# Attention on one core: scores and row-maximum units share one ring of six PSUM banks, in issue order, with units dealt unevenly

## The chip, the cores and the metric

One Trainium2 (trn2) chip, one of its cores. The metric is the device time of one execution in microseconds. The kernel before took 4117.5, 4120.7 and 4122.4 us in three runs, a median of 4120.7 us. All stages below lie inside that one execution.

## What is computed

Two layers on `x` of shape (2, 2048, 512). The first is a cumulative-mean attention with a two-layer feed-forward; the change does not touch it. The second is a transformer block with adaptive layer norm:

```python
q, k, v = split(h @ w_qkv + b_qkv)            # 16 heads of 32; rotary on q and k, first 32 columns
scores = einsum('bqhd,bkhd->bhqk', qh, kh) / sqrt(32)
scores = scores + transpose(rel_table[_rel_bucket(n)], (2, 0, 1))[None]
attn = softmax(scores, axis=-1)               # over 2048 keys
ctxv = einsum('bhqk,bkhd->bqhd', attn, vh)
x = x + g_msa * (ctxv @ w_out + b_out)
...                                           # layer norm, MLP with tanh-gelu
```

Everything is float32. The relative bias changes only within a band around the diagonal; beyond it it is one of two constants per head.

## The kernel before, in words

`layers` runs the stages one behind the other: preparation, first layer, QKV projection, `attention`, context projection, MLP. Only `attention` changes. It works on 16 pairs of heads (2 batches x 8), each with 2048 queries and 2048 keys.

**The row maximum comes first.** For a pair, `unit(n, u, e)` (128 of them, UNITS) multiplies 128 queries with 512 keys on PE (L1109, one matmul into a PSUM bank), and DVE reduces the bank to its row maximum: by TENSOR_REDUCE (L1231), or, where the 512 keys touch the bias band, by a custom operation that adds the band first (L1227, 44 of 128 units). When the 128 units of a pair are through, `maxima` (L1236 to L1245, four small DVE operations) makes the negated maximum and its two float32r parts, and eight DMAs of SP put them into two rows of `q`. So every score matmul of that pair has its row maximum taken off by the contraction itself.

**Then the scores, transposed.** A pair has 64 steps (STEP) of two heads (a = 0, 1): `scores` multiplies 128 keys with 512 queries (L1115, one matmul into a bank). On 22 of the 64 steps, those where `segment(t)` is not empty, the key tile touches the band, and DVE adds the band to 128, 256 or 384 columns of the bank (L1252). ACT takes the exponential from the bank to an SBUF ring of eight steps (L1194).

**Products and sums.** Per two steps `product` (L1125) multiplies the four exponentials with values: four matmuls into four groups of 32 partitions of bank 6, each issued by the hardware as two passes, so eight matmul records. GpSimd adds the exponentials of two steps (L1293). Per four steps `total` (L1135) multiplies those sums with ones into bank 7, eight matmul records again. After every 16 steps ACT copies bank 6 to SBUF (`take_products`, L1178) and bank 7 (`take_sums`, L1183), and SP stores both; the next product waits for the first copy (`av_taken`), the next total for the second (`sum_taken`).

**The order on PE is written out** in `pair(n, u)`. In step t it is score 0, unit, score 1, unit: two units per step, those of the next pair (in the last eight steps, EARLY, those of the pair after the next). After the step's four matmuls: at t = 1 the last product and at t = 2 the last total of the pair before; at every odd t from 3 the product of steps t-3 and t-2; at every t with t % 4 == 2 from 6 the total of steps t-6 to t-3.

**The banks.** Scores turn over banks 0 to 2 and wait for the exponential three scores before (`exp_done`); units turn over banks 3 to 5 and wait for the maximum three units before (`unit_max`). 128 units of pair 0 and 16 of pair 1 run ahead of everything, with no scores beside them. The last pair has no units beside it. The pairs 1 to 15 are run as a loop of three pairs per turn (four turns on PE and ACT) and the rest written out; DVE has its own loop.

Of the kernel before, what the change touches and what calls it, by code (L numbers as in the profile page):

```python
# [6 lines left out]
ALU = mybir.AluOpType  # L7
# [936 lines left out]
def attention(nc, g):  # L944
# [7 lines left out]
    with ctx:  # L952
# [12 lines left out]
        PER = UNITS // STEP  # L965
        EARLY = 8
        LOOPS = (PAIRS - 2) // SETS
        RB = 3
# [26 lines left out]
        st = lambda u, t, a: ps[:, (u * 2 * STEP + 2 * t + a) % RB, :]  # L995
        s1 = lambda u, e: ps[:, RB + (u * UNITS + e) % RB, :]
# [21 lines left out]
        E0, A0, Q0, U0 = RB - 1, RING // 2 - 1, ADDED // 2 - 1, RB - 1  # L1018
# [16 lines left out]
        def units_of(n, u, t):  # L1035

            ahead, at = (1, t + EARLY) if t < STEP - EARLY else (2, t + EARLY - STEP)
# [65 lines left out]
        def _(pe):  # L1103
            def unit(n, u, e):
                a, qt, kc = e // (QB * NCH), e // NCH % QB, e % NCH
                if e == 0:
                    pe.wait_ge(qk_in[u], (n // SETS) * 160 + 160 + START)
                pe.wait_ge(unit_max, n * UNITS + (e - RB + 1 + U0) + START)
                pe.matmul(s1(u, e), q[0:MROW, u, a, qt * P:(qt + 1) * P], k[0:MROW, u, a, kc * CH:(kc + 1) * CH],  # L1109
                          start=True, stop=True).then_inc(unit_mm, 1)  # L1110

            def scores(n, u, t, a):
                qc, kt = t // QB, t % QB
                pe.wait_ge(exp_done, n * (2 * STEP) + (2 * t + a - RB + 1 + E0) + START)
                pe.matmul(st(u, t, a), k[:, u, a, kt * P:(kt + 1) * P], q[:, u, a, qc * CH:(qc + 1) * CH],  # L1115
                          start=True, stop=True).then_inc(st_mm, 1)

            def product(n, u, d):
                qc, kd = d // QD, d % QD
                pe.wait_ge(exp_done, n * (2 * STEP) + (4 * d + 4 + E0) + START)  # L1120
                if kd == 0:
                    pe.wait_ge(av_taken, n * NQC + qc + START)
                for i in range(4):
# [5 lines left out]
            def total(n, f):  # L1129
                qc, kf = f // QQ, f % QQ  # L1130
                pe.wait_ge(added, n * DUOS + (2 * f + 2 + A0) + START)
                if kf == 0:
                    pe.wait_ge(sum_taken, n * NQC + qc + START)
                for i in range(4):
# [4 lines left out]
            def pair(n, u):  # L1139
                begun = not isinstance(n, int) or n > 0  # L1140
                pe.wait_ge(m_in, n * 128 + 128 + START)
                for t in range(STEP):
                    units = units_of(n, u, t)
                    for a in range(2):
                        scores(n, u, t, a)
                        if units:
                            unit(*units[a])
                    if t == 1 and begun:
                        product(n - 1, (u - 1) % SETS, DUOS - 1)
                    if t == 2 and begun:  # L1150
                        total(n - 1, QUADS - 1)
                    if t % 2 == 1 and t >= 3:
                        product(n, u, (t - 3) // 2)
                    if t % 4 == 2 and t >= 6:
                        total(n, (t - 6) // 4)
# [4 lines left out]
            for e in range(UNITS):  # L1160
                unit(0, 0, e)
            for e in range(PER * EARLY):
                unit(1, 1, e)
# [10 lines left out]
        def _(act):  # L1174
            def take_products(n, qc):
                act.wait_ge(av_mm, n * DUOS + ((qc + 1) * QD + A0) + START)
                act.wait_ge(cx_out[qc % 2], n * (32 * (NQC // 2)) + 32 * (qc // 2) + START)
                act.activation(cx[:, qc % 2, :], av, ACT.Copy).then_inc(av_taken, 1)  # L1178

            def take_sums(n, qc):  # L1180
                act.wait_ge(sum_mm, n * QUADS + ((qc + 1) * QQ + Q0) + START)
                act.wait_ge(sx_out[qc % 2], n * (64 * (NQC // 2)) + 64 * (qc // 2) + START)
                act.activation(sx[:, qc % 2, :], sums, ACT.Copy).then_inc(sum_taken, 1)  # L1183

            def pair(n, u):
                for t in range(STEP):
                    for a in range(2):
                        act.wait_ge(st_mm, n * (2 * STEP) + (2 * t + a + 1) + START)
                        if segment(t):
                            act.wait_ge(band_added, n * n_adds + (ADDS[t] + a + 1) + START)  # L1190
# [3 lines left out]
                        act.activation(pe_ring[:, t % RING, a, :], st(u, t, a), ACT.Exp).then_inc(exp_done, 1)  # L1194
# [7 lines left out]
                    if t - 1 in TAKE_AT:  # L1202
                        take_sums(n, TAKE_AT[t - 1])
# [12 lines left out]
        def _(dve):  # L1216
            def unit(n, u, e):
# [4 lines left out]
                dve.wait_ge(unit_mm, n * UNITS + (e + 1) + START)  # L1222
                if 4 * kc <= qt + 1 and 4 * kc + 3 >= qt - 1:
                    at = PAD + kc * CH - (qt - 1) * P
                    dve.wait_ge(unit_max, n * UNITS + (e - 1 + U0) + START)
                    dve.sem_inc(held, 1)
                    dve.tensor_tensor_reduce(out=trash[:, e % 2, :], in0=s1(u, e), in1=wide[:, u, a, at:at + CH],  # L1227
                                             scale=1.0, scalar=-3.0e38, op0=ALU.add, op1=ALU.max,
                                             accum_out=out).then_inc(unit_max, 1)
                else:  # L1230
                    dve.tensor_reduce(out, s1(u, e), AX.X, ALU.max).then_inc(unit_max, 1)  # L1231
# [15 lines left out]
            def add_band(n, u, t, a):  # L1247
                lo, hi = segment(t)
                qc, kt = t // QB, t % QB
                bank = st(u, t, a)[:, (lo - 4 * qc) * P:(hi + 1 - 4 * qc) * P]  # L1250
                dve.wait_ge(st_mm, n * (2 * STEP) + (2 * t + a + 1) + START)
                dve.tensor_tensor(bank, bank, wt[:, u, a, (lo - kt + 1) * P:(hi - kt + 2) * P],  # L1252
# [704 lines left out]
```

## Time and profile before

| | |
|---|---|
| median of 3 runs | 4120.7 us (4117.5 to 4122.4) |
| the profiled execution | 4120.69 us, of it span 4118.9 us |
| mean granted TensorE clock over the span | 0.952 |
| DVE busy | 2366.2 us, 57% |
| ACT busy | 1540.5 us, 37% |
| GpSimd busy | 1978.2 us, 48% |
| units (L1109) on PE | from 1115.6 us to 3049.3 us |
| scores (L1115) on PE | from 1203.7 us to 3160.3 us |

Times in rows are from the span's start. A matmul row gives the start and the modelled duration; matmuls overlap in the pipeline, so what one costs PE is the distance from its start to the next start, not its duration. "[0.63 <-ACT cx L1178]" behind a row is the idle time of the engine ahead of it and who ended it.

### The profile page before, as it was taken

To read this page: it belongs to the slowest core of one execution; us is meant where nothing else is said; L and a number is where in the kernel's file an instruction comes from. 1 tells how busy PE (TensorE), PEld (TensorE's weight loads), DVE (VectorE), ACT (ScalarE), POOL (GpSimd) and SP (SyncE) were. 2 spreads that over 40 slices of the span, in tenths; PEclk is the share of its full clock that TensorE was granted. 3 is DMA by queue.
4 is the path that set the end of the run, shared out by engine and by line. 5 is a ranking of instruction groups with operands and counts; after the bars stand their busy time and mean duration, and the time that the engine had idled before them with its cause. 6 is when DMAs were issued, how large, how long until landed. Compare 5 with 4: busy or idle time off the path is not lost. (4 is left out here: it accounts for less than half of the span.)

```text
span 4118.9 us, 62117 instructions
## 1 busy us (share of the span) xinstructions
PE 3733.3 (91%) x17724; PEld 2220.5 (54%) x17724; DVE 2366.2 (57%) x4632; ACT 1540.5 (37%) x2628; POOL 1978.2 (48%) x977
## 2 busy tenths in 40 slices
PE   6889999499699999999999999999996659999998
PEld 3677777377444444444434444444432448888887
DVE  3344534344498787777777777778851852222222
ACT  2111111122016565555656555656665111111111
POOL 1343443343216666565656666666665543333333
PEclk8899999799769999999999999999998889999999
DMA  6432231445620222211222212222001951000000
GB/s 228 130 113 70 70 108 46 147 169 196 181 61 12 58 58 61 58 39 28 60 58 58 61 23 45 60 58 58 12 9 58 317 179 42 31 31 31 31 31 31
DMA packets 178959, 320.84 MB, mean 78 GB/s; under 512 B 53795, under 2 KB 70339, under 8 KB 168775
## 3 DMA queue, kind: packets, MB, share of 16 engines
q1 hardware_dynamic: 170437, 311.39, 26.3%
q10 hardware_dynamic: 8256, 6.29, 0.6%
q8 instruction: 119, 1.95, 0.2%
q14 instruction: 147, 1.20, 0.1%
HBM read 219.44 MB, written 103.95 MB: 79 GB/s over the span
## 5 line engine op out<-in xcount | busy, mean ns | idle before, releaser
L1293 POOL TENSOR_TENSOR probs<-probs 128x1024 f32<-128x1024 f32 x512 | 1221.0, 2385 | 868.2 <-ACT probs L1194 868.2
L1194 ACT ACTIVATE probs<-ps 128x512 f32<-128x512 f32 x2048 | 1127.0, 598 | 768.6 <-PE ps L1115 473.2
L1231 DVE TENSOR_REDUCE mx<-ps 128x1 f32<-128x512 f32 x1344 | 886.4, 685 | 183.2 <-PE ps L1109 183.2
L1115 PE MATMUL ps<-q,k 128*128 128x512 f32 x2048 | 898.4, 444 | 39.1 <-ACT probs L1194 29.9
L1109 PE MATMUL ps<-k,q 126*128 126x512 f32 x2048 | 847.3, 427 | 52.2 <-DMA v<-v_d 32.0
L1115 PEld LDWEIGHTS ps<-q,k 128*128 128x128 f32 x2048 | 382.2, 188 | 811.3 <-ACT probs L1194 688.1
L1227 DVE CUSTOM_DVE_ANT_0 trash<-ps,wide 128x512 f32<-128x512 f32 x704 | 475.1, 687 | 157.5 <-PE ps L1109 130.1
L1125 PE MATMUL ps<-probs,v 128*32 128x512 f32 x4096 | 548.9, 608 | 7.3 <-ACT cx L1178 6.8
L1109 PEld LDWEIGHTS ps<-k,q 126*128 126x128 f32 x2048 | 403.8, 197 | 150.4 <-DVE mx L1227 47.6
L1801 POOL TENSOR_TENSOR u_lo<-u,u_hi 128x512 fp32r<-128x512 f32 x128 | 176.0, 1377 | 447.9 <-DVE u_hi L1751 447.9
L1252 DVE TENSOR_TENSOR ps<-ps,wt 128x256 f32<-128x256 f32 (+2 forms) x704 | 306.4, 439 | 138.3 <-PE ps L1115 136.8
L1751 DVE CAST u_hi<-u 128x512 fp32r<-128x512 f32 x128 | 55.7, 440 | 510.0 <-ACT u L1696 510.0
L1696 ACT ACTIVATE u<-ps,b 128x512 f32<-128x512 f32 x128 | 88.4, 690 | 530.4 <-PE ps L59 514.6
L1135 PE MATMUL ps<-probs,ones 128*32 128x512 f32 x2048 | 272.7, 605 | 1.4 <-POOL probs L1293 1.4
L57 PE MATMUL ps<-h_hi,w_hi 128*128 128x512 f32 x512 | 201.3, 393 | 5.4 <-POOL h_lo L1796 4.9
L57 PE MATMUL ps<-w_hi,u_hi 128*128 128x512 f32 x512 | 200.7, 392 | 2.9 <-POOL u_lo L1801 2.9
L59 PE MATMUL ps<-h_hi,w_lo 128*128 128x512 f32 x512 | 200.2, 391 | 0.0
L58 PE MATMUL ps<-h_lo,w_hi 128*128 128x512 f32 x512 | 200.2, 391 | 0.0
L59 PE MATMUL ps<-w_hi,u_lo 128*128 128x512 f32 x512 | 199.3, 389 | 0.0
L58 PE MATMUL ps<-w_lo,u_hi 128*128 128x512 f32 x512 | 199.2, 389 | 0.0
L654 POOL TENSOR_TENSOR a_lo<-attn,a_hi 128x512 fp32r<-128x512 f32 x64 | 82.3, 1291 | 225.1 <-ACT a_hi L548 225.0
L1125 PEld LDWEIGHTS ps<-probs,v 128*32 128x32 f32 x4096 | 80.8, 108 | 189.6 <-issue 100.4
(213 smaller groups left out, 4817.8 us busy)
## 6 DMA issues: line engine op xcount, KB each, us to landing
rb<-ratio_d SPq DMA_DIRECT2D x128, 128.0 KB, 4.4
q<-q_hi_d SPq DMA_DIRECT2D x32, 512.0 KB, 8.2
k<-k_hi_d SPq DMA_DIRECT2D x32, 512.0 KB, 10.7
ctx_t_d<-cx SPq DMA_DIRECT2D x128, 128.0 KB, 2.3
x<-x_d SPq DMA_DIRECT2D x16, 1024.0 KB, 5.6
xk<-in_x_t SPq DMA_DIRECT2D x8, 1024.0 KB, 11.4
xt<-in_x_chunks SPq DMA_DIRECT2D x8, 1024.0 KB, 7.9
y<-in_x_tiles SPq DMA_DIRECT2D x8, 1024.0 KB, 5.5
```

What stands on the lines that cost most here:

```text
L57: pe.matmul(out, w_hi, x_hi, start=start, stop=False)
L58: pe.matmul(out, w_hi, x_lo, start=False, stop=False)
L59: return pe.matmul(out, w_lo, x_hi, start=False, stop=stop)
L1109: pe.matmul(s1(u, e), q[0:MROW, u, a, qt * P:(qt + 1) * P], k[0:MROW, u, a, kc * CH:(kc + 1) * CH], start=True, stop=True).then_inc(unit_m ...
L1115: pe.matmul(st(u, t, a), k[:, u, a, kt * P:(kt + 1) * P], q[:, u, a, qc * CH:(qc + 1) * CH], start=True, stop=True).then_inc(st_mm, 1)
L1125: mm = pe.matmul(av[HD * i:HD * i + HD, :], v[:, u, t % QB, HD * a:HD * a + HD], pe_ring[:, t % RING, a, :], start=kd == 0, stop=kd == QD - 1)
L1135: mm = pe.matmul(sums[HD * i:HD * i + HD, :], ones[:, :], pp[:, (2 * f + i // 2) % ADDED, i % 2, :], start=kf == 0, stop=kf == QQ - 1)
L1194: act.activation(pe_ring[:, t % RING, a, :], st(u, t, a), ACT.Exp).then_inc(exp_done, 1)
L1227: dve.tensor_tensor_reduce(out=trash[:, e % 2, :], in0=s1(u, e), in1=wide[:, u, a, at:at + CH], scale=1.0, scalar=-3.0e38, op0=ALU.add, op ...
L1231: dve.tensor_reduce(out, s1(u, e), AX.X, ALU.max).then_inc(unit_max, 1)
L1252: dve.tensor_tensor(bank, bank, wt[:, u, a, (lo - kt + 1) * P:(hi - kt + 2) * P], ALU.add).then_inc(band_added, 1)
L1293: pool.tensor_tensor(pp[:, d % ADDED, :, :], pe_ring[:, 2 * d % RING, :, :], pe_ring[:, (2 * d + 1) % RING, :, :], ALU.add).then_inc(added, 1)
```

## The change

- `st` and `s1` go. There are six banks (BANKS) in one ring for scores and units alike, used in the order in which PE issues them (`turns`, `bank`). The i-th user waits for what emptied the bank of the user six places before it: an exponential if that was a score, a maximum if it was a unit (`bank_free`).
- Two units in every step become one in each of the 22 band steps and two or three in the 42 others (`COUNT`: 22 of them get three); 128 per pair as before. A step's order is score, unit, score, remaining units (`users`). Ahead of pair 0 stand 128 + 12 units instead of 128 + 16.
- `total` moves one step back, to t % 4 == 3 from t = 7, and to t = 3 for the last one of the pair before: it now stands directly behind a product. ACT's copy of the sums moves from one step behind that of the products to two steps behind.
- Waits change places: of several waits ahead of an instruction the one expected to come last is now last, and ACT drops the wait for the score matmul where it waits for the band anyway.

```diff
-        RB = 3
+        BANKS = 6
...
-        st = lambda u, t, a: ps[:, (u * 2 * STEP + 2 * t + a) % RB, :]
-        s1 = lambda u, e: ps[:, RB + (u * UNITS + e) % RB, :]
...
-        def units_of(n, u, t):
+        COUNT = [1 if segment(t) else 2 for t in range(STEP)]
+        plain = [t for t in range(STEP) if not segment(t)]
+        for i in range(UNITS - sum(COUNT)):
+            COUNT[plain[i * len(plain) // (UNITS - sum(1 if segment(t) else 2 for t in range(STEP)))]] += 1
+        LATE = sum(COUNT[STEP - EARLY:])
+        FIRST = [LATE + sum(COUNT[:t]) for t in range(STEP - EARLY)] + [sum(COUNT[STEP - EARLY:t]) for t in range(STEP - EARLY, STEP)]
+
+        def users(n, t):
+
+            ahead = 1 if t < STEP - EARLY else 2
+            units = [("unit", ahead, FIRST[t] + i) for i in range(COUNT[t])]
             if isinstance(n, int) and n + ahead >= PAIRS:
-                return []
-            return [(n + ahead, (u + ahead) % SETS, PER * at + i) for i in range(PER)]
+                units = []
+            between = min(max(len(units) - 1, 0), 1)
+            return [("score", t, 0)] + units[:between] + [("score", t, 1)] + units[between:]
...
+            def bank_free(n, i):
+                if i >= BANKS:
+                    m, user = n, turns(n)[i - BANKS][1]
+                elif isinstance(n, int) and n == 0:
+                    m, user = 0, ("unit", 1, LATE - BANKS + i)
+                else:
+                    m, user = n - 1, turns(n - 1 if isinstance(n, int) else n)[i - BANKS][1]
+                if user[0] == "score":
+                    pe.wait_ge(exp_done, m * (2 * STEP) + (2 * user[1] + user[2] + 1 + E0) + START)
+                else:
+                    pe.wait_ge(unit_max, m * UNITS + (user[1] * UNITS + user[2] + 1 + U0) + START)
...
                 for t in range(STEP):
-                    units = units_of(n, u, t)
-                    for a in range(2):
-                        scores(n, u, t, a)
-                        if units:
-                            unit(*units[a])
+                    for kind, x, y in users(n, t):
+                        if kind == "unit" and y == 0:
+                            pe.wait_ge(qk_in[(u + x) % SETS], (n + x) // SETS * 160 + 160 + START)
+                        bank_free(n, i)
+                        if kind == "score":
+                            scores(n, u, x, y, bank(n, u, i))
+                        else:
+                            unit(n + x, (u + x) % SETS, y, bank(n, u, i))
+                        i += 1
                     if t == 1 and begun:
                         product(n - 1, (u - 1) % SETS, DUOS - 1)
-                    if t == 2 and begun:
-                        total(n - 1, QUADS - 1)
                     if t % 2 == 1 and t >= 3:
                         product(n, u, (t - 3) // 2)
-                    if t % 4 == 2 and t >= 6:
-                        total(n, (t - 6) // 4)
+                    if t == 3 and begun:
+                        total(n - 1, QUADS - 1)
+                    if t % 4 == 3 and t >= 7:
+                        total(n, (t - 7) // 4)
...
                     if t == 2 and begun:
                         take_products(n - 1, NQC - 1)
-                    if t == 3 and begun:
+                    if t == 4 and begun:
                         take_sums(n - 1, NQC - 1)
```

## Rows read from the trace of the kernel before

**Rows 1.** The page: PE over the span, and the granted clock in 40 slices.

```profile
PE 3733.3 (91%) x17724; PEld 2220.5 (54%) x17724; DVE 2366.2 (57%) x4632; ACT 1540.5 (37%) x2628; POOL 1978.2 (48%) x977
PEclk8899999799769999999999999999998889999999
```

**Rows 2.** Windows: columns as in the first row; opening, pair 2, pair 9, last pair.

```profile
core 0: us, PE busy (x) PEld busy (x) DVE busy (x) ACT busy (x) POOL busy (x), PEclk, DMA share, GB/s
1115.00:1203.00 88.00, 86.03 (x143) 41.05 (x143) 85.94 (x194) 0.00 (x0) 0.00 (x0) 0.50 0.27 58
...
1449.80:1573.40 123.60, 120.15 (x644) 50.92 (x640) 98.40 (x222) 74.42 (x137) 76.39 (x32) 1.00 0.24 51
2325.10:2452.30 127.20, 120.00 (x645) 50.95 (x641) 99.37 (x223) 75.16 (x138) 77.84 (x33) 1.00 0.23 50
3063.00:3161.40 98.40, 91.35 (x516) 28.05 (x512) 17.57 (x44) 71.84 (x136) 76.09 (x32) 1.00 0.05 12
```

**Rows 3.** Timeline of PE, steps without a band: start us, us, engine line operation.

```profile
2301.01 0.50 PE L1115 MATMUL ps<-q,k 128*128 128x512 f32 x1
2301.34 0.40 PE L1109 MATMUL ps<-k,q 126*128 126x512 f32 x1
...
2302.74 0.39 PE L1109 MATMUL ps<-k,q 126*128 126x512 f32 x1
2303.06 1.07 PE L1125 MATMUL ps<-probs,v 128*32 128x512 f32 x8
2304.05 0.50 PE L1115 MATMUL ps<-q,k 128*128 128x512 f32 x1
...
2305.18 1.06 PE L1135 MATMUL ps<-probs,ones 128*32 128x512 f32 x8
2306.18 0.50 PE L1115 MATMUL ps<-q,k 128*128 128x512 f32 x1
```

**Rows 4.** Line 1125 within one product: duration ns min/median/max.

```profile
L1125 PE MATMUL ps<-probs,v x8: 592/604/617, 2300.0 to 2300.5; 128*32 128x512 f32 x8
```

**Rows 5.** Groups by line, 1203 to 3040 us: busy us, mean ns, idle before.

```profile
L1227 DVE CUSTOM_DVE_ANT_0 trash<-ps,wide 128x512 f32<-128x512 f32 x654 | 441.9, 687 | 142.7 <-PE ps L1109 130.1 <-issue 6.2
L1115 PEld LDWEIGHTS ps<-q,k 128*128 128x128 f32 x1894 | 357.2, 189 | 746.0 <-ACT probs L1194 629.1 <-issue 67.2
```

**Rows 6.** Timeline of DVE and ACT beside Rows 3.

```profile
2301.74 2.06 ACT L1194 ACTIVATE probs<-ps 128x512 f32<-128x512 f32 x4 [0.76 <-PE ps L1115]
2301.78 1.89 DVE L1231 TENSOR_REDUCE mx<-ps 128x1 f32<-128x512 f32 x3 [0.69 <-PE ps L1109]
```

**Rows 7.** Timeline where a pair begins (steps 1 to 3), PE, DVE and ACT.

```profile
2203.76 0.50 PE L1115 MATMUL ps<-q,k 128*128 128x512 f32 x1 [0.39 <-ACT probs L1194]
...
2204.43 1.06 PE L1125 MATMUL ps<-probs,v 128*32 128x512 f32 x8
...
2205.59 0.56 DVE L1252 TENSOR_TENSOR ps<-ps,wt 128x384 f32<-128x384 f32 x1
...
2206.06 0.68 DVE L1231 TENSOR_REDUCE mx<-ps 128x1 f32<-128x512 f32 x1
...
2208.80 0.59 ACT L1178 ACTIVATE cx<-ps 128x512 f32<-128x512 f32 x1
...
2209.45 1.07 PE L1125 MATMUL ps<-probs,v 128*32 128x512 f32 x8 [0.63 <-ACT cx L1178]
```

**Rows 8.** Timeline around the maxima of a pair (steps 55 to 57).

```profile
2308.32 0.09 DVE L1227 DVE_READ_ACCUMULATOR2_ANT mx<- 128x1 f32 x1
...
2310.84 0.69 DVE L1227 CUSTOM_DVE_ANT_0 trash<-ps,wide 128x512 f32<-128x512 f32 x1 [0.31 <-issue]
...
2311.59 0.50 PE L1109 MATMUL ps<-k,q 126*128 126x512 f32 x1 [1.36 <-DVE mx L1227]
```

**Rows 9.** Timeline where PE's loop of three pairs turns.

```profile
2077.58 0.49 PE L1115 MATMUL ps<-q,k 128*128 128x512 f32 x1 [2.60 <-issue]
...
2079.43 0.79 PE L1115 MATMUL ps<-q,k 128*128 128x512 f32 x1
```

More of the change, by code:

```diff
@@ L1033, in attention, with turns, bank @@
             n_adds += 2 if segment(t) else 0
-        def units_of(n, u, t):
-            ahead, at = (1, t + EARLY) if t < STEP - EARLY else (2, t + EARLY - STEP)
-            if isinstance(n, int) and n + ahead >= PAIRS:
-                return []
-            return [(n + ahead, (u + ahead) % SETS, PER * at + i) for i in range(PER)]
+        COUNT = [1 if segment(t) else 2 for t in range(STEP)]
[7 more added lines that the diff above has]
+            units = [("unit", ahead, FIRST[t] + i) for i in range(COUNT[t])]
+            if isinstance(n, int) and n + ahead >= PAIRS:
+                units = []
+            between = min(max(len(units) - 1, 0), 1)
+            return [("score", t, 0)] + units[:between] + [("score", t, 1)] + units[between:]
+        def turns(n):
+            return [(t, user) for t in range(STEP) for user in users(n, t)]
+        FULL = len(turns(None))
+        OPENING = UNITS + LATE
+        def bank(n, u, i):
+            before = OPENING + u * FULL if not isinstance(n, int) else OPENING + sum(len(turns(m)) for m in range(n))
+            return ps[:, (before + i) % BANKS, :]
         TAKE_AT = {(c + 1) * QB + 2: c for c in range(NQC - 1)}
@@ L1159, in _ @@
             pe.wait_ge(const_done, 9 + START)
[L1160 to L1163, printed above, removed]
+            pe.wait_ge(qk_in[0], 160 + START)
+            for e in range(OPENING):
+                if e == UNITS:
+                    pe.wait_ge(qk_in[1], 160 + START)
+                if e >= BANKS:
+                    pe.wait_ge(unit_max, e - BANKS + 1 + U0 + START)
+                unit(e // UNITS, e // UNITS, e % UNITS, ps[:, e % BANKS, :])
             pair(0, 0)
@@ L1216, in _, with unit @@
         def _(dve):
-            def unit(n, u, e):
+            def unit(n, u, e, scores):
                 a, qt, kc = e // (QB * NCH), e // NCH % QB, e % NCH
@@ L1230, in unit @@
                 else:
[L1231 removed]
+                    dve.wait_ge(unit_mm, n * UNITS + (e + 1) + START)
+                    dve.tensor_reduce(out, scores, AX.X, ALU.max).then_inc(unit_max, 1)
             def maxima(n):
@@ L1274, in _ @@
             dve.wait_ge(const_done, 9 + START)
-            for e in range(UNITS):
-                unit(0, 0, e)
-            maxima(0)
-            for e in range(PER * EARLY):
-                unit(1, 1, e)
+            for e in range(OPENING):
+                unit(e // UNITS, e // UNITS, e % UNITS, ps[:, e % BANKS, :])
+                if e == UNITS - 1:
+                    maxima(0)
             with dve.Fori(0, LOOPS) as i:
```

66 lines of the change are left out of this document (31 added, 35 removed).

## Prediction, made before the change was run

> **What bounds the kernel now.** I read the page first: PE is busy 91% of the span [rows 1], and the attention stage takes half the span, from the first unit at 1115 us to the last score at 3160 us. The chain of waits follows only the end of the program (the MLP) and says nothing of this stage. Next the windows, cut at the starts of pairs: an ordinary pair takes 123.6 us, in which PE shows 120.2 us of matmul, DVE 98.4, ACT 74.4 and GpSimd 76.4, at full clock [rows 2]. Busy PE is no proof, since its matmuls overlap, so third comes PE's timeline, for the distance from start to start [rows 3]. Six distances from the unit at 2301.34 to the one at 2302.74 make 1.40 us: 0.233 us for a 512-column matmul. The first score after a product is followed 0.33 us later (0.10 too much), the product starts 0.32 us after the last unit (0.09 too much), and the next score 0.99 us after the product's start. Two steps with one product come to 3.04 us (2301.01 to 2304.05), one step with a total 2.13 us (2304.05 to 2306.18), and the one after it, with a product, as much. So four steps cost PE 3.04 + 2.13 + 2.14 = 7.31 us when nothing is late, and a pair 16 x 7.31 = 117.0 us. The pair takes 123.6, so **6.6 us per pair are waits, and 117 us are PE's own work**. What can be won is in both parts. The largest sum against the score's weight load is ACT's exponentials, 629 us over 15 pairs [rows 5], but most of it is the 0.8 us behind each product, which PE would spend in the product anyway.
>
> **Totals behind products.** A product is eight records in two passes. They span 1.07 us while one lasts 0.604 us [rows 3, 4], so the second pass starts 0.46 us after the first, and two passes take 0.91 us. What follows a product today is a full-width score, 0.99 us after its start, with another 0.10 us until the pipeline runs again, and 0.09 us were lost ahead of it. A total directly behind a product is the same form, four groups of 32 columns, and should start 0.91 us after it, where the second pass ends. Then a total costs 0.91 instead of 0.99 + 0.10 + 0.09 = 1.18, nearly 0.30 us less with rounding; four steps come to 2 x 3.05 + 0.91 = 7.01 us. The total's data are one step older than before, so GpSimd's additions (76 us of 123) cannot make it wait. Per pair 16 x 7.01 = 112.2 us, a gain of 4.8 us. A run of nothing but 512-column matmuls shows none of these seams; they belong to the change between full width and 32-column groups.
>
> The Trainium skill says the same in "TensorEngine Tiling (Array Packing)", Key Properties: a change of tiling mode drains TensorE. By that rule alone the joined pair of operations saves one drain in three; the 0.10 and 0.09 us in the rows are its price here, and the sum above goes by them.
>
> **Uneven units.** DVE's TENSOR_REDUCE comes every 0.61 to 0.63 us (three in 1.89 us, [rows 6]); a unit in the band keeps it 0.69 us and a little more [rows 5]; a 384-column band addition holds it 0.47 us (2205.59 to 2206.06, [rows 7]). A band step today is two units and two additions, up to 2 x 0.62 + 2 x 0.47 = 2.2 us of DVE against 1.83 us of PE: DVE falls behind, and PE waits for exponentials behind it (0.39 us in rows 7 on one score, with more of the same on the steps around). Afterwards it is 0.62 + 0.94 = 1.56 us of DVE; PE then has three matmuls per step, and two steps with a product cost 3.04 - 2 x 0.233 = 2.57 us, with a total as well 3.48. DVE's 3.1 us for two such steps are over in the one and under in the other: about 0.4 us late in each of four short stretches of 384-column steps, 1.6 us per pair. In the other steps there are two or three units: five per two steps are 3.1 to 3.3 us of DVE against 3.04 + 0.23 = 3.28 us of PE, or 4.19 with a total. That is close, and I put 0.15 us on each of some eleven short stretches, 1.7 us.
>
> **One ring of six.** When scores and units alternate, as today, "three scores ago" and "three units ago" are both six matmuls ago. The distance in matmuls does not grow. What the one ring does is to keep it at six where the mixture changes: at least 0.33 + 5 x 0.233 = 1.50 us after a product. Against this stand 0.73 us from a score to its exponential and about 0.5 to 0.6 more for the exponential, and 0.44 us from a unit to DVE plus 0.61 [rows 3, 6]: 1.3 and 1.1 us, both inside. The last pair has scores only: today a score there waits for the third before it, later for the sixth. It takes 98.4 us, or 6.15 us per four steps [rows 2]; without waits two steps would take 3.04 - 4 x 0.233 = 2.11, four with the joined total 5.13, so 82 us, and with 2 us of waits 84.4. GpSimd needs 76 us there and ACT 72, so neither takes over. This gives 14 us.
>
> **What stays late.** At t = 3 of each pair the first product waits for ACT's copy of bank 6. From the product at 2204.43, scores come at 2205.43, the additions at 2205.6 and (behind one unit) 2206.7, the exponentials at 2206.2 and 2207.3, the copy done at about 2208.4; PE, with six matmuls only, is there at 2207.0. That is 1.4 us, where today it was 0.63 [rows 7], as a total lay between. The joined total helps nothing in this one place. At t = 19 the same copy may cost 0.35 us. Around the maxima DVE takes no unit from 2308.4 to 2310.8, and a unit on PE waits 1.36 us [rows 8]; later the last unit lies ahead of a product and a total together, so part is covered: 1.2 us. Together 1.4 + 0.35 + 1.6 + 1.7 + 1.2 = 6.25 us, about as much as the waits today. A pair then takes 112.2 + 6.3 = 118.5, 5.0 us less than 123.5.
>
> **What is nearly free.** At three turns of PE's loop it stands idle for 2.60 us, and matmuls then last 0.79 us instead of 0.50 [rows 9], so that pair takes 127.2 [rows 2]; nothing in the change shortens that. The reordered waits are checks of 0.1 us or less on ACT, DVE and GpSimd, none of which bounds; bounds -1 to +1 us in all, I take 0. Each matmul keeps one wait, as before. Ahead of pair 0, 140 units replace 144 and DVE takes 0.60 us for one (85.9 us for 143, [rows 2]): 2.4 us, of which the landing of the maxima leaves 1.
>
> **Sum.** 15 pairs x 5.0 + 14 + 1 = 90 us. The profiled execution took 4120.69 us (span 4118.9), the same as the median of 4120.7, so no shift: **4031 us**. For the bounds, waits per pair of 2.5 us give 15 x 8.8 + 16 = 148 us, so 3973; of 10 us, 15 x 1.3 + 12 = 31, so 4089.
>
> **Rivals.**
> (a) *The ring and the deal remove nearly all waits*, 2.5 us per pair left: 3973 us. For it: DVE and PE would be even in both kinds of step. Against: the copy at t = 3 and the maxima are untouched. Chance 0.13.
> (b) *The seam gains nothing*, or the same sum is eaten by waits: a total costs 1.18 us wherever it stands. Then a pair takes 117.0 + 6.3 = 123.3 and only the last pair gains, 98.4 - 89: 15 x 0.2 + 9 + 1 = 13 us, 4107 us. Against: two passes of one product, back to back, are 0.46 us apart. Chance 0.12.
> (c) *DVE becomes the bound in the steps with three units, and it is slower.* The place is score, unit, score, unit, unit: the second of two neighbouring units comes free one service of 0.605 us later. It decides if the time from a unit's issue to its bank's return passes 1.50 us in every window between products and is not covered by the product itself; then 32 x 0.605 = 19.4 us per pair, 112.2 + 19.4 = 131.6, +8.1 each: 4120.7 + 15 x 8.1 - 14 = 4228 us. Against: DVE has 98.4 us of work per pair and a 2.4 us gap, 101 of 112. Chance 0.11.
> (d) *The clock falls at each pair's start.* PE stood 2.60 us, and the granted clock went down behind it; it stood 1.36 us at the maxima and stayed at 1.00 over the pair [rows 2, 8, 9]. If the 1.4 us at t = 3 grows to the first kind, each pair pays what the turn pays beyond its idle time, 127.2 - 123.5 - 2.6 = 1.1 to 1.9 us: 12 x 1.9 = 23 us, 4054 us. The Trainium skill has a case of this kind in "TensorE: Matmul & The Clock Gate", A second HAM failure mode: small idle times between groups of matmuls, from turning through PSUM banks, made the clock go up and down. Chance 0.06.
>
> **How the numbers follow.** Forecast 0.58, (a) 0.13, (b) 0.12, (c) 0.11, (d) 0.06. The range takes in the forecast with its bounds, (a), (d) and (b): 3970 to 4110. A measurement of this kernel tells 0.2% (8 us) from no change. Faster by more: the forecast, (a), (d) and half or more of (b), 0.83 with a little taken off for the unknown, 0.81; within 0.2%: 0.07; slower: 0.12.
>
> **What would show it.** In the changed profile: a total's start 0.91 us behind a product's start (a step right), or 0.99 and more (b). The distance between the first scores of two ordinary pairs: 118.5. The wait of the product at t = 3 for ACT's copy, 1.4 us; a unit's wait behind the maxima near 1.2; the last pair near 84 us. Weight loads of units waiting for DVE more than 5 us per pair would speak for (c), a granted clock below 1.00 in ordinary pairs for (d). I would be wrong most simply if DVE's queue, at 90% of the shorter pair, does not recover within the long stretches.

## Result and profile after

The changed kernel takes **3986.7 us**, the median of 6 runs (3983.3 to 3991.8), beside 4119.1 us for the kernel before in as many: a ratio of **0.9678, 95% interval 0.9667 to 0.9689**. The forecast was 4031. The gain is 132 us where 90 were worked out.

The page of the changed kernel, PE and the granted clock, answers to [rows 1]:

```profile
PE 3622.1 (91%) x17724; PEld 2269.8 (57%) x17724; DVE 2333.3 (59%) x4632; ACT 1502.7 (38%) x2628; POOL 1978.1 (50%) x977
PEclk8899999799959999999999999999997889999999
```

As many matmuls as before, and PE's share of the span is the same 91%: the share does not show that anything was won. The windows, again cut at the first scores of pairs, do: pair 2, pair 9 (a turn of PE's loop lies in it) and the last pair, to hold against [rows 2].

```profile
1427.80:1543.30 115.50, 113.55 (x642) 54.44 (x641) 96.01 (x220) 72.12 (x136) 76.39 (x32) 1.00 0.25 54
...
2244.00:2364.30 120.30, 115.82 (x642) 54.58 (x641) 96.12 (x220) 72.11 (x136) 78.67 (x33) 0.99 0.24 52
2938.30:3024.70 86.40, 81.03 (x508) 30.39 (x510) 16.70 (x44) 68.28 (x134) 74.42 (x33) 1.00 0.06 13
```

An ordinary pair takes 115.5 us instead of 123.6. The two profiled executions can be cut at the first unit, the first score, the first score of the last pair and the last total. The stage begins 5.2 us earlier (1110.5 against 1115.7 us), which is not of the change: the first unit comes anywhere from 1110.5 to 1116.9 us in the profiles of this study. The opening is 1.9 us shorter. The pairs 0 to 14 take 1741.3 us instead of 1859.3 (118 less, 7.9 each), the last pair to its last total 90.9 instead of 102.1 (11.2 less). What follows takes 958.0 us instead of 953.8 (4.1 more), again not of the change: it varies from 950 to 962 us in these profiles. Together that is 132.1 us, the difference of the spans.

PE's timeline in steps without a band (start us, us), against [rows 3]:

```profile
2154.04 0.50 PE L1141 MATMUL ps<-q,k 128*128 128x512 f32 x1
2154.38 0.40 PE L1136 MATMUL ps<-k,q 126*128 126x512 f32 x1
...
2156.01 0.40 PE L1136 MATMUL ps<-k,q 126*128 126x512 f32 x1
2156.34 1.06 PE L1151 MATMUL ps<-probs,v 128*32 128x512 f32 x8
2157.23 1.04 PE L1161 MATMUL ps<-probs,ones 128*32 128x512 f32 x8
2158.20 0.50 PE L1141 MATMUL ps<-q,k 128*128 128x512 f32 x1
```

The total starts 0.89 us after the product, and the score 0.97 us after the total. Product and total together cost 1.86 us to the next score; apart they cost 0.99 + 0.99 and another 0.10 + 0.09 at the second seam (a seam is a change between full-width matmuls and the groups of 32 columns), 2.17. The seven distances from the unit at 2154.38 to the one at 2156.01 are 0.233 us each: five units in two steps, and nothing waits.

The start of a pair (steps 0 to 3), against [rows 7]:

```profile
2128.09 0.72 PE L1141 MATMUL ps<-q,k 128*128 128x512 f32 x2
...
2129.70 1.06 PE L1151 MATMUL ps<-probs,v 128*32 128x512 f32 x8
2129.91 0.08 DVE L1263 DVE_READ_ACCUMULATOR2_ANT mx<- 128x1 f32 x1
2129.91 1.02 DVE L1289 TENSOR_TENSOR ps<-ps,wt 128x384 f32<-128x384 f32 x2
...
2130.70 0.74 PE L1141 MATMUL ps<-q,k 128*128 128x512 f32 x2
...
2133.01 0.60 ACT L1212 ACTIVATE cx<-ps 128x512 f32<-128x512 f32 x1
...
2133.76 1.07 PE L1151 MATMUL ps<-probs,v 128*32 128x512 f32 x8 [1.38 <-ACT cx L1212]
...
2134.64 1.05 PE L1161 MATMUL ps<-probs,ones 128*32 128x512 f32 x8
```

Steps 0 and 1, both in the band, take 2.61 us (2128.09 to 2130.70), just PE's own 2.6: VectorE's additions no longer hold PE. The rows also show the order of a band step: the two scores stand side by side (x2) and the one unit behind them, so that VectorE does both additions of a step before the unit. The order score, unit, score, named for every step where the change is described, holds only in steps with two or three units. At step 3 the product waits 1.38 us for ScalarE's copy. Around the maxima ([rows 8]) the unit waits 0.49 us instead of 1.36:

```profile
2229.51 0.09 DVE L1263 DVE_READ_ACCUMULATOR2_ANT mx<- 128x1 f32 x1
...
2231.39 0.69 DVE L1263 CUSTOM_DVE_ANT_0 trash<-ps,wide 128x512 f32<-128x512 f32 x1 [0.31 <-issue]
...
2232.14 0.73 PE L1136 MATMUL ps<-k,q 126*128 126x512 f32 x2 [0.49 <-DVE mx L1263]
```

The list of waits from 1197 to 2938 us (total us, times, longest) shows who held PE's queue:

```profile
PEld ps L1141 <- DVE mx L1268: 198.7, 237, 0.8
...
PEld ps L1141 <- ACT probs L1230: 122.7, 182, 1.1
...
PE ps L1151 <- ACT cx L1212: 19.4, 14, 1.4
```

The scores' weight loads stood behind exponentials for 629 us before [rows 5]; now a score's bank was as often a unit's, and both names stand there, with at most 1.1 us at a time. Much of it lies behind products and totals, where it costs nothing: the timeline of the pair's start has 0.84 us of it behind a product with no idle time of PE's matmuls. The third row is the one that costs time: 14 waits, 1.4 us each.

The same wait moved the clock in two pairs. In pair 9 the product and the total behind it ran at the lower of the clock's two levels, 1.2 GHz, and to the next score they took 3.54 us (2250.00 to 2253.54) instead of 1.86; the window around them has the granted clock in its third column from the end:

```profile
2250.00 1.94 PE L1151 MATMUL ps<-probs,v 128*32 128x512 f32 x8 [1.38 <-ACT cx L1212]
...
2251.70 1.91 PE L1161 MATMUL ps<-probs,ones 128*32 128x512 f32 x8
```

```profile
2249.00:2254.00 5.00, 4.00 (x18) 1.03 (x19) 1.55 (x4) 1.83 (x4) 3.61 (x2) 0.66 0.24 56
```

Pair 3 shows the same (a mean of 0.66 from 1549 to 1554 us). In the other pairs the wait is as long and the clock stays at 1.00.

### The profile page after: what moved, and what is told of

Same layout as the page of the kernel before. It is cut to its first block and busy times, and to the rows that moved or that the text cites. A ratio compares the mean times of both kernels' runs of the same rounds, so it can differ in the third digit from the quotient of the medians.

```text
span 3986.8 us, 61413 instructions
## 1 busy us (share of the span) xinstructions
PE 3622.1 (91%) x17724; PEld 2269.8 (57%) x17724; DVE 2333.3 (59%) x4632; ACT 1502.7 (38%) x2628; POOL 1978.1 (50%) x977
## 5 line engine op out<-in xcount | busy, mean ns | idle before, releaser
L1230 ACT ACTIVATE probs<-ps 128x512 f32<-128x512 f32 x2048 | 1102.1, 601 | 677.2 <-PE ps L1141 450.1
L1268 DVE TENSOR_REDUCE mx<-ps 128x1 f32<-128x512 f32 x1344 | 872.4, 684 | 134.9 <-PE ps L1136 133.5
L1136 PE MATMUL ps<-k,q 126*128 126x512 f32 x2048 | 802.3, 427 | 41.1 <-DMA v<-v_d 32.4
L1141 PE MATMUL ps<-q,k 128*128 128x512 f32 x2048 | 801.5, 425 | 9.3 <-issue 6.3
L1141 PEld LDWEIGHTS ps<-q,k 128*128 128x128 f32 x2048 | 372.1, 189 | 519.1 <-DVE mx L1268 198.7
L1289 DVE TENSOR_TENSOR ps<-ps,wt 128x256 f32<-128x256 f32 (+2 forms) x704 | 276.6, 438 | 177.6 <-PE ps L1141 177.3
```

The lines of the kernel that those rows point to most:

```text
L1136: pe.matmul(out, q[0:MROW, u, a, qt * P:(qt + 1) * P], k[0:MROW, u, a, kc * CH:(kc + 1) * CH], start=True, stop=True).then_inc(unit_mm, 1)
L1141: pe.matmul(out, k[:, u, a, kt * P:(kt + 1) * P], q[:, u, a, qc * CH:(qc + 1) * CH], start=True, stop=True).then_inc(st_mm, 1)
L1230: act.activation(pe_ring[:, t % RING, a, :], bank(n, u, at["score", t, a]), ACT.Exp).then_inc(exp_done, 1)
L1268: dve.tensor_reduce(out, scores, AX.X, ALU.max).then_inc(unit_max, 1)
L1289: dve.tensor_tensor(near, near, wt[:, u, a, (lo - kt + 1) * P:(hi - kt + 2) * P], ALU.add).then_inc(band_added, 1)
```

## Experiments

Twelve kernels, each timed beside the kernel before on its chip. "Pair" is the distance between the first scores of an ordinary pair and the next; "last pair" goes from the first score of the last pair to 1.0 us after the start of its last score. Two steps with the product or the product and total behind them are called a stretch: short where a product alone follows, long where product and total follow.

| kernel | us | ratio to before (95%) | pair | last pair |
|---|---|---|---|---|
| before | 4119 to 4121 | 1 | 123.5 | 98.3 |
| ring and waits only (a_ring_only) | 4093.8 | 0.9936 (0.9919 to 0.9952) | 122.6 | 87.7 |
| totals only (b_total) | 4105.3 | 0.9966 (0.9952 to 0.9980) | 123.0 | 104.4 |
| changed, even deal (a_even) | 4059.2 | 0.9849 (0.9833 to 0.9866) | 120.5 | 86.4 |
| changed, totals at old place (a_total_old) | 4053.6 | 0.9835 (0.9818 to 0.9852) | 119.9 | 87.7 |
| changed | 3986.7 | 0.9678 (0.9667 to 0.9689) | 115.5 | 86.4 |
| changed, two rings (a_two_rings) | 4167.8 | 1.0114 (1.0097 to 1.0131) | 125.8 | 106.1 |
| changed, waits in old order (a_waits_old) | 4014.8 | 0.9749 (0.9733 to 0.9765) | 117.5 | 86.4 |
| changed, VectorE's waits old (a_dve_wait_old) | 3999.7 | 0.9701 (0.9684 to 0.9718) | 116.4 | 86.4 |
| before, VectorE's waits new (b_dve_wait_new) | 4115.8 | 0.9993 (0.9984 to 1.0002) | 123.3 | 98.3 |
| changed, joined products (a_products_joined) | 4050.1 | 0.9831 (0.9814 to 0.9847) | 120.1 | 85.2 |
| changed, total first (a_total_first) | 3968.1 | 0.9636 (0.9621 to 0.9651) | 114.4 | 82.4 |
| changed, copy early (a_copy_early) | 3962.1 | 0.9622 (0.9601 to 0.9643) | 113.8 | 81.9 |
| the same, four units moved (a_copy_and_deal) | 3954.8 | 0.9603 (0.9589 to 0.9616) | 113.6 | 81.8 |

### The parts, one by one

**Even deal.** The changed kernel with two units in each step:

```diff
-        COUNT = [1 if segment(t) else 2 for t in range(STEP)]
-        plain = [t for t in range(STEP) if not segment(t)]
-        for i in range(UNITS - sum(COUNT)):
-            COUNT[plain[...]] += 1
+        COUNT = [2] * STEP
```

> The changed kernel with two units in every step again; ring of six, totals behind products and waits as changed. If the uneven deal is what took the waits away (the changed pair has about 4 us of them, the one before 6.6), the band steps fall behind again on VectorE: 2 to 3 us per pair back, 15 pairs, so 3986.7 + 30 to 45 = 4017 to 4032. Rival, the ring of six alone holds the band steps: within 8 us of 3987.

It takes 4059.2 us; a window of one pair:

```profile
2173.00:2293.50 120.50, 116.32 (x641) 54.00 (x641) 96.73 (x221) 73.35 (x137) 76.30 (x32) 1.00 0.24 52
```

The pair is 5.0 us longer, twice what was expected. By the starts of scores, step 3 takes 4.56 us and the band steps 23 and 43 take 3.59, against 4.11, 2.70 and 2.65 with the uneven deal (they have one matmul more, 0.23 us). The six banks alone do not hold the band steps. The edit changes two things at once: a band step gets its second unit back, and with it the order score, unit, score, unit in place of score, score, unit. No run tells how much of the 72 us is the number of units and how much their place.

**Totals back.** The changed kernel with the totals at t % 4 == 2:

```diff
-                    if t == 3 and begun:
+                    if t == 2 and begun:
                         total(n - 1, QUADS - 1)
-                    if t % 4 == 3 and t >= 7:
-                        total(n, (t - 7) // 4)
+                    if t % 4 == 2 and t >= 6:
+                        total(n, (t - 6) // 4)
```

> The changed kernel with the totals back at t % 4 == 2 and the copy of the sums one step after that of the products. By the seam, a total costs 0.33 us more in 16 places of a pair (0.88 + 0.97 for product and total back to back against 0.99 + 0.99 + 0.10 + 0.09): 5.3 us per pair less 0.9 where the copy of the products hides behind it, 16 pairs: +70 us, 4057. Rival, the seam is worth nothing and the gain came from waits: 3987 to 3995.

```profile
2169.50:2289.40 119.90, 118.49 (x641) 51.88 (x641) 98.01 (x220) 72.72 (x136) 76.42 (x32) 1.00 0.24 52
```

4053.6 us; the pair is 4.4 us longer, the size that the seams give. "The seam is worth nothing" falls.

**Ring and waits only**, both undone at once:

> The changed kernel with an even deal and the totals at their old place: what stays is the ring of six and the order of waits. In alternation the distance is six matmuls as before, so the ordinary pairs gain nothing and the last pair, scores alone, gains 9 us: 4119 - 10 = 4109. Rival, the one ring by itself removes the waits of the ordinary pairs: 3 us per pair or more, under 4070.

```profile
2191.80:2314.40 122.60, 120.13 (x641) 51.42 (x640) 97.81 (x221) 74.46 (x136) 76.37 (x32) 1.00 0.24 51
```

4093.8 us, 27 less than before, where 10 were expected. The last pair gained 10.6 us, and the ordinary pair 0.9 to 1.0, which the equal distance of six matmuls does not explain. So the waits were tried by themselves, below. Those runs do not settle it: VectorE's order alone does nothing in the kernel before, and the other engines' waits were not put into it.

**Totals only.** The kernel before with only the totals and the copy of the sums moved:

> The kernel before with the totals alone moved behind the products (and the copy of the sums with them), two rings of three and two units per step kept. By the seam 5.3 - 0.9 us per pair if no new wait comes: 4119 - 70 = 4049. Rival, the joined pair leaves the three-bank rings short and VectorE's band steps behind, and waits take half of it: 4080 or more.

4105.3 us: 15 us gained instead of 70. Steps without a band gained as forecast: steps 8 to 11 take 6.98 us, against 7.33 before. The band steps gave it back: steps 0 to 3 take 9.43 us, against 8.82 before, and steps 20 to 23 take 8.51, against 7.78 (medians over the pairs). The start of a pair, PE's rows:

```profile
2318.93 0.50 PE L1115 MATMUL ps<-q,k 128*128 128x512 f32 x1 [0.53 <-ACT probs L1194]
...
2320.29 1.06 PE L1125 MATMUL ps<-probs,v 128*32 128x512 f32 x8 [0.61 <-ACT cx L1178]
...
2321.17 1.04 PE L1135 MATMUL ps<-probs,ones 128*32 128x512 f32 x8
```

The seam is right here too (0.88 us). With a total no longer between two products, VectorE gets its time to catch up in one piece of 1.9 us where there were two of 1.0. That this is why the band steps fall behind is my reading of the rows; no run isolates it. The last pair even became 6.1 us longer, with three banks for all scores.

**The parts do not add.** On two units per step the totals bring 15 us without the ring and 35 with it (4093.8 to 4059.2); on the uneven deal 67 (4053.6 to 3986.7). The deal brings 40 us under the old totals (4093.8 to 4053.6) and 72 under the new ones (4059.2 to 3986.7). What one part brings depends on whether the others are there.

### The ring

The changed kernel with banks 0 to 2 for scores and 3 to 5 for units again:

```diff
-            before = OPENING + u * FULL if not isinstance(n, int) else OPENING + sum(...)
-            return ps[:, (before + i) % BANKS, :]
+            kind, x, y = turns(n)[i][1]
+            if kind == "score":
+                return ps[:, (u * 2 * STEP + 2 * x + y) % 3, :]
+            return ps[:, 3 + ((u + x) % SETS * UNITS + y) % 3, :]
```

> The changed kernel (3986.7 us) with two rings of three banks again, one for scores and one for units; the uneven deal, the totals behind products and the waits stay. With score, unit, score in a band step, three scores ago is 4.5 matmuls ago instead of 6, 1.15 us after a product instead of 1.50, while a score with a 384-column band addition is back after 1.8 us: 0.3 to 0.6 us in each of 44 band places and 0.2 in steps of three units, together 5 us per pair and 10 in the last pair: 4070. Rival, the deal alone is what helps and the ring only serves the last pair: 3986.7 + 10 = 3997.

It takes 4167.8 us, **slower than the kernel before**. A pair, and steps 2 and 3 (DVE and PE):

```profile
2219.80:2345.60 125.80, 120.54 (x643) 53.17 (x641) 96.62 (x220) 72.99 (x136) 76.23 (x33) 1.00 0.23 50
```

```profile
2223.59 1.03 DVE L1286 TENSOR_TENSOR ps<-ps,wt 128x384 f32<-128x384 f32 x2 [0.41 <-PE ps L1138]
...
2224.84 0.50 PE L1138 MATMUL ps<-q,k 128*128 128x512 f32 x1 [0.58 <-ACT probs L1227]
```

With three banks, four scores in two band steps wait for each other, and VectorE stands idle in the band steps that the deal was to relieve. The loss is 10 us per pair and 20 in the last, twice the 5 and 10 expected. With this deal and this order of users the one ring is needed; without it the deal and the joined totals cost more than they bring. The expectation took a band step for score, unit, score; with the two scores side by side, three scores ago is four or five matmuls ago. Two rings with the unit between the scores were not tried, so the 181 us to the changed kernel are the price of the ring for this order and not for every one.

### The order of waits

```diff
                 if 4 * kc <= qt + 1 and 4 * kc + 3 >= qt - 1:
-                    dve.wait_ge(unit_max, n * UNITS + (e - 1 + U0) + START)
                     dve.wait_ge(unit_mm, n * UNITS + (e + 1) + START)
+                    dve.wait_ge(unit_max, n * UNITS + (e - 1 + U0) + START)
```

The first kernel undoes this and every other reordering on PE, ScalarE, VectorE and GpSimd, and has ScalarE wait for the score matmul ahead of the band again; the second this one alone; the third puts VectorE's new order into the kernel before.

> The changed kernel with every wait back in its old order on all four engines, and ScalarE waiting for the score matmul ahead of the band again. The kernel with only ring and waits gained 1.0 us per ordinary pair, which an equal distance of six matmuls does not explain. If the waits made it: 15 us more, 4002. Rival, the order of waits costs nothing that shows: within 8 us of 3987.

> The changed kernel with one wait order undone: on VectorE a banded unit waits for its matmul first and for the unit two before it second, as before. With every wait in the old order the kernel took 28 us more. There a banded unit queued behind a TENSOR_REDUCE started 0.60 to 0.75 us after it instead of 0.60, and 0.12 us later behind its matmul where VectorE was idle. If VectorE's order made the 28 us: 2 us per pair, 4010 to 4015. Rival, it is ScalarE's waits (two in a row ahead of an exponential in the band, two more on every fourth one): within 8 us of 3987.

> The kernel before with only VectorE's wait order changed. There VectorE had 98 us of work in 123.5 us, but was behind in the band steps. If the order frees VectorE where it is late: 0.5 to 1 us per pair, 4119 - 8 to 15 = 4104 to 4111; if VectorE's slack takes it all: 4119 +- 4.

4014.8, 3999.7 and 4115.8 us. All waits together are worth 28 us in the changed kernel and 2.0 us per ordinary pair. VectorE's order is about half, 13 us and 0.9 per pair, but this is the weaker figure: its runs scatter (3987.3 to 4003.5), and the interval of its ratio, 0.9684 to 0.9718, overlaps that of the changed kernel, 0.9667 to 0.9689. In the kernel before the same edit shows no difference. The other half lies with ScalarE, PE or GpSimd and was not taken apart; three falls of the clock more in that profiled execution (five against two) may be up to 5 us of it. In the timeline of the kernel before, a banded unit starts on VectorE 0.71 us after its matmul when VectorE is idle:

```profile
2313.35 0.40 PE L1109 MATMUL ps<-k,q 126*128 126x512 f32 x1
...
2314.06 0.69 DVE L1227 CUSTOM_DVE_ANT_0 trash<-ps,wide 128x512 f32<-128x512 f32 x1 [0.72 <-PE ps L1109]
```

and of the changed kernel 0.58 us after it:

```profile
2225.91 0.40 PE L1136 MATMUL ps<-k,q 126*128 126x512 f32 x1
...
2226.49 0.69 DVE L1263 CUSTOM_DVE_ANT_0 trash<-ps,wide 128x512 f32<-128x512 f32 x1 [0.33 <-PE ps L1136]
```

That is the edit and not the kernel: over all banded units that found VectorE idle, the median is 0.70 us with the old order (the kernel before, a_dve_wait_old, a_waits_old) and 0.59 with the new one (the changed kernel, b_dve_wait_new). But in the changed kernel only 30 banded units of some 650 find VectorE idle. More often one is queued behind a TENSOR_REDUCE, and there it starts on average 0.605 us after that one started, and 0.641 with the old order. About 20 such places and 2 idle ones make 1.0 us of VectorE per pair, and 0.9 reached the time. In the kernel before, 134 banded units find VectorE idle, each starts 0.12 us sooner with the new order, and the time does not change: there VectorE had time to spare at these places.

### Why not join more

```diff
-                    if t % 2 == 1 and t >= 3:
-                        product(n, u, (t - 3) // 2)
+                    d = (t - 3) // 2
+                    if t % 4 == 3 and d % QD != 0:
+                        product(n, u, d - 1)
+                        product(n, u, d)
+                    elif t % 4 == 3 or t % 4 == 1 and d > 0 and d % QD == QD - 1:
+                        product(n, u, d)
```

> The changed kernel with two products and the total in one block every four steps in 12 of 16 places. Another seam of about 0.27 us is saved each time: 12 x 0.27 = 3.3 us per pair, so 3987 - 50 = 3937, if seams are all that counts. Rival, the banks: a block lasts 2.7 us in which six full banks give VectorE at most 1.9 us of units, and the twenty matmuls after it (4.7 us of TensorE, 6 us of VectorE) then wait for banks; VectorE's 96 us plus 12 to 16 idle times of 0.8 us and these waits make the pair 118 to 122 us, 4030 to 4080.

4050.1 us, a pair 120.1 us, inside the rival's range. In a block of two products and a total, and ahead of it:

```profile
2191.15 0.19 PEld L1136 LDWEIGHTS ps<-k,q 126*128 126x128 f32 x1 [0.41 <-DVE mx L1272]
...
2193.63 1.92 PE L1151 MATMUL ps<-probs,v 128*32 128x512 f32 x16
2194.02 0.08 DVE L1267 DVE_READ_ACCUMULATOR2_ANT mx<- 128x1 f32 x1
2194.02 1.28 DVE L1272 TENSOR_REDUCE mx<-ps 128x1 f32<-128x512 f32 x2
...
2195.37 1.04 PE L1161 MATMUL ps<-probs,ones 128*32 128x512 f32 x8
...
2197.12 0.69 DVE L1272 TENSOR_REDUCE mx<-ps 128x1 f32<-128x512 f32 x1 [1.81 <-PE ps L1136]
```

Each product costs 0.87 us (2193.63 to 2195.37 for two), so the seam is saved. But VectorE has emptied the six banks at 2195.3 and stands idle for 1.81 us. The time it loses is missing where four steps pass before the next block. In the four steps ahead of the block shown (the one before starts at 2185.72) a unit's weight load stands 0.41 us behind VectorE, the first row, and three more loads up to 2192.96 stand 0.3 us each. Seams are worth saving only while six banks of work cover the block.

### Two better kernels

**The copy first.** ScalarE copies bank 6 ahead of the two exponentials of its step instead of behind them:

```diff
                 for t in range(STEP):
+                    if t == 2 and begun:
+                        take_products(n - 1, NQC - 1)
+                    if t in TAKE_AT:
+                        take_products(n, TAKE_AT[t])
                     for a in range(2):
...
-                    if t == 2 and begun:
-                        take_products(n - 1, NQC - 1)
...
-                    if t in TAKE_AT:
-                        take_products(n, TAKE_AT[t])
```

> The changed kernel with ScalarE's copy of bank 6 ahead of the two exponentials of its step instead of behind them. The product at t = 3 waits 1.38 us for this copy in every pair, the one at t = 19 about 0.2, and in the last pair four places 1.1 to 1.7. If these waits are lost time: 15 x 1.5 + 4 = 27 us less, 3960. Rival, the six matmuls ahead of that product are held by VectorE and the exponentials anyway, so that another wait takes the place: less than 8 us gained.

3962.1 us, as expected. The product of step 3 comes with no wait for the copy:

```profile
2124.54 0.60 ACT L1212 ACTIVATE cx<-ps 128x512 f32<-128x512 f32 x1
...
2125.37 1.06 PE L1151 MATMUL ps<-probs,v 128*32 128x512 f32 x8
```

```profile
2121.30:2235.10 113.80, 113.32 (x641) 54.31 (x641) 95.95 (x221) 72.11 (x137) 76.43 (x32) 1.00 0.25 55
```

Step 3 takes 2.67 us instead of 4.11; nothing takes the wait's place. ScalarE has 72 us of work in the pair, so a copy that delays an exponential by 0.6 us costs nothing, and a copy that PE waits for costs all of its delay. In the profiled execution the clock stands at 1.00 from pair 0 into the last pair (third column from the end), through the turns of the loop as well. That the missing wait is the reason is not shown: a_products_joined keeps the wait, and its clock did not fall in this stage either.

```profile
1210.00:2990.00 1780.00, 1765.92 (x9995) 837.25 (x9997) 1441.82 (x3305) 1136.93 (x2150) 1206.58 (x507) 1.00 0.23 50
```

**The total ahead of the product** wherever both stand in one step, which covers the same wait from PE's side:

> The changed kernel with the total ahead of the product wherever both stand in one step. The product at t = 3 waits 1.38 us for ScalarE's copy; a total ahead of it covers 0.9 of that in each pair, and as much in three more places of the last pair: 15 x 0.9 + 4 = 17 us less, 3969. The seam between the two is worth the same in this order. Rival, the total is not ready in time (GpSimd's addition ends after the matmuls of the step): a wait of up to 0.7 us in some steps takes the gain, within 8 us of 3987 or above.

3968.1 us, as expected (3969). Step 3 takes 3.26 us, 0.85 less than 4.11, about the length of a total; what is left of the wait for the copy is 0.39 us.

**Four units moved**, with the early copy:

```diff
+        for off, on in ((5, 7), (33, 34), (45, 46), (57, 58)):
+            COUNT[off] -= 1
+            COUNT[on] += 1
```

> The kernel with the early copy of bank 6 (3962 us), and four units moved out of steps that still showed a wait (t = 5, 33, 45 and 57, 0.37 + 0.26 + 0.37 + 0.7 us per pair) into steps ahead of a product and total (t = 7, 34, 46, 58). If these waits are the units that VectorE cannot take in the short stretch: up to 1.3 us per pair, 3962 - 20 = 3942. Rival, the waits are of the band and the maxima and move with them: within 8 us of 3962.

```profile
2116.60:2230.20 113.60, 113.12 (x641) 54.31 (x640) 96.06 (x220) 72.46 (x137) 76.39 (x32) 1.00 0.26 55
```

3954.8 us, the lowest median of the study, but not told from the kernel with the early copy alone (the two intervals overlap, and the pair is 0.2 us shorter). The 20 us expected did not come; the rival, within 8 us of 3962, holds. At step 5 the time falls from 2.62 to 2.14 us for one matmul less (0.23), but step 7 gets that matmul, and in pairs 4 and 7 steps 0 and 1 take 1.4 to 1.5 us longer than in the others.

## Why the prediction came out as it did

**Direction and bound: as forecast.** PE bounds the stage, the gain is in seams and waits, and 3986.7 lies in the range. It lies 44 us below the forecast, for the reasons that follow; the sum per pair was 118.5 us and 115.5 came out.

**Totals behind products: right, a little small.** Forecast 0.91 us from product to total; measured 0.89, and the score comes 0.97 instead of 0.99 us after the total. The joined total so adds 0.89 + 0.97 - 0.99 = 0.87 us. Four steps come to about 2 x 3.05 + 0.87 = 6.97 us instead of 7.01, a pair to 111.5 us instead of 112.2. By the Trainium skill, "TensorEngine Tiling (Array Packing)", Key Properties, the drain goes with the change of mode: the trace agrees, with 0.87 to 0.89 us between operations of one mode against 0.99 to a full-width one, and the lost 0.10 and 0.09 gone. What the forecast did not see is that this part alone would bring next to nothing: in the kernel before, the waits would have eaten it (15 us of 70).

**"The reordered waits are nearly free": wrong.** Forecast -1 to +1 us, measured 28. I reasoned that the checks are 0.1 us or less, for which I had no row, and that none of these engines bounds. But VectorE with 96 us of 115.5 is late in many short stretches though it is not the bound over the pair, and then even 0.04 us on average ahead of a queued banded unit moves PE. This is the larger part of the 44 us: with the waits in the old order the kernel takes 4014.8 us and a pair 117.5, which leaves 16 us and 1.0 us per pair to the other steps.

**The waits that stay** were mis-sized with it: 6.3 us per pair forecast, 115.5 - 111.5 = 4.0 measured, and 117.5 - 111.5 = 6.0 with the waits in the old order. That the last figure comes so near the forecast is in part luck, for the single terms are off on both sides. In the changed kernel they measure:

- The copy at t = 3 was put at 1.4 and took 1.38, but not by the way forecast. The forecast put a unit between the two additions of step 2; in the rows both additions stand together, and what they wait for is the unit of step 1, done behind the product.
- The copy at t = 19 was put at 0.35 and took 0.2.
- The maxima were put at 1.2; the wait is 0.49, and step 57 takes about 0.75 more than its own time.
- The 1.6 us of the four short stretches of band steps are nil. I charged two steps with four 384-column additions, 3.1 us, but each stretch has one such step and one with 256 columns (2 x 0.34 + 2 x 0.47 + 2 x 0.61 = 2.84 us), and what VectorE has left of that at the stretch's end is done behind the product.
- Of the 1.7 us of the other steps some 1.1 are there, in steps 5, 25, 33 and 45, next to the band or with six units in one stretch, and not spread over all.

**The ring.** That the distance stays six where the mixture changes was named, but it had no price: 181 us between two rings and one under this deal and this order of users, and no more than 27 us, the waits included, under an even deal and the old totals. The last pair was forecast 14 us shorter and became 11 to 12, since four products wait there for the copy, 4.8 us together (with the early copy it takes 81.9 us).

**The rivals.** (a), nearly no waits, came closer in time than in kind: at 3973 it asked for 2.5 us of waits where 4.0 are left, and the wait for the copy that stood against it is there. (b) falls with 0.89 us in the trace and a_total_old. (c), VectorE late behind neighbouring units, did not come for one ring of six with blocks of 1.9 us. PE waiting for banks on the slow side was seen where the cover is missing: in a_products_joined (120.1 us per pair) and in a_two_rings.

(d), the clock, came in part. In the profiled execution it fell in 2 of the 15 pairs, 3 and 9, each time beside the wait of 1.38 us for the copy, and cost about 1.6 us each; (d) had 1.9 us in twelve pairs. Behind the three turns of the loop, where PE stood 1.9 to 2.4 us, it did not fall in this execution, though in the kernel before it did at [rows 9]. With the early copy the wait is gone and no fall was seen, but none was seen in a_products_joined either, which keeps the wait; a_waits_old and a_dve_wait_old have two falls each beside it, in pairs 3 and 9 and in pairs 3 and 6. The Trainium skill tells of such a case in "TensorE: Matmul & The Clock Gate", A second HAM failure mode, where small idle times while turning through PSUM banks make the clock go up and down. The trace agrees in kind, in 2 waits of 15. Why these two is open; pairs 3, 6 and 9 are also those in which VectorE's loop turns, and there its first addition comes 1.29 us after the score instead of 0.53, but pair 6 kept its clock here.

## What to carry to other kernels

Cost a seam by start-to-start distances, and then ask what had used it as cover: here, where the second engine has 80% of the pair's time, the totals alone brought 15 us and on top of the rest 67, the ring and waits alone 27. Size the ring by the longest block in which its producer is silent, and let unlike users share one ring once their mixture varies and two users of one kind come to stand side by side. Put the copy that frees an accumulator ahead of work that has slack, and look at the order of waits on every engine that is ever late, not only on the one that bounds.

## What was not expected of the hardware

Products back to back start 0.87 us apart, a total 0.88 to 0.89 us after a product, against 0.91 by the two passes of a single product. The order of two waits ahead of a custom operation on VectorE, one of them long fulfilled, moves its start after its matmul from 0.70 to 0.59 us; all reorderings of the change are worth 28 us of 4015. A wait of PE of 1.38 us was followed by the lower clock in two pairs of fifteen, and waits of 1.9 to 2.4 us in the same execution were not. And the turn of the loop still makes its pair longer: 118.4, 120.0 and 120.3 us against 115.5. Of that, PE's own stop is 2.0 to 2.4 us, VectorE's late start 0.9, and the rest, in two of the three pairs, the clock.
